# The second form of the attention keys, made on chip instead of loaded

## Chip, core and metric

The kernel runs on one core of a Trainium2 chip. The metric is the device time of one execution in microseconds (us); the median of the runs shown is compared. TensorE multiplies matrices, VectorE and ScalarE work elementwise, GpSimd does little in the stage at hand, and SyncE only issues transfers (DMA). All numbers are 32-bit floats. TensorE products that need full precision are made as three passes over a high and a low part of each operand (`product`, lines 51 to 53).

## What is computed

A recommendation tower over 1024 samples, with a complex-valued block inside. Two encoders give a real and an imaginary state of 4 positions by 512 features for each sample; queries, keys and values are projected from them, and 8 heads of 64 features attend over the 4 positions with the magnitude of a complex score. The part that matters here:

```python
ar = einsum('bhnd,bhmd->bhnm', qr, kr) + einsum('bhnd,bhmd->bhnm', qi, ki)
ai = einsum('bhnd,bhmd->bhnm', qi, kr) - einsum('bhnd,bhmd->bhnm', qr, ki)
mag = sqrt(ar ** 2 + ai ** 2 + 1e-08) * HD ** (-0.5)
w = softmax(mag, axis=-1)
out_r, out_i = w @ vr, w @ vi        # then Wo_r, Wo_i, and further stages
```

With the query stacked as (qr, qi) over 128 partitions, `ar` is its product with the keys in a first form (kr, ki), and `ai`, up to its sign, that with a second form (-ki, kr). Only the square of `ai` is used.

## The kernel before

The program is a sequence of stages, each with its own block of engine programs and a barrier between: `encoders`, `projections`, `attention`, `superposition`, `tower`. What passes from one stage to the next lies in DRAM. Samples go in 8 chunks of 128, that is 512 rows (sample and position) a chunk.

**Projections** (from line 710). For each chunk TensorE makes six groups of products (Q real and imaginary, K real and imaginary, V real and imaginary). ScalarE evicts the two Q groups to `stage_a` and stores them; VectorE evicts the K groups (L856) and V groups (L859) to `stage_d`, which SyncE stores (L773). After K imaginary ScalarE also writes its negative from `stage_d` to `stage_a` (L816) and stores that as kind 6 of the array `qkv`, 1024 KB a chunk; VectorE waits for this negation (`neg_out`) before the first V group overwrites `stage_d`.

**Attention** (from line 894). Per chunk:

- SyncE (`load`) waits until all four score pairs of the chunk before are done (`pair_done`), then issues 12 loads of 512 KB, each into 64 partitions: for each half of the heads (even, then odd) and each component, `q` (L960), the first form `kk[..., 0, :]` (L961) and the second form `kk[..., 1, :]` (L962). The second form is read from kind 6 (negated K imaginary) for partitions 0 to 63 and from kind 2 (K real) for partitions 64 to 127. Then it waits for the value products of the chunk before (`av_done`) and issues two loads of `v` of 1024 KB (L966).
- TensorE makes the scores in four pairs of heads, `HEADS` = (0, 2), (4, 6), (1, 3), (5, 7), 32 small matmuls each pair (L1134), into banks 0 to 3. Pairs 0 and 1 need the even half of the loads, pairs 2 and 3 the odd half (`q_landed`). Its order is written out by hand (`rest`): eight products of the output projection of the chunk before, then the scores with eight more of these products in between (after indices 4, 5, 7, 8, 10, 11, 13, 14), then the 16 products of the second component, then the value products (L1152). One such product is three matmuls (L51 to L53).
- VectorE masks and reduces each pair (L1054, L1058), then does the small softmax steps, spreads the weights (L1086, L1094), and after the value products takes the low part `o_lo` of each head's result (L1101).
- ScalarE takes the square root and the exponential (L1003, L1005), evicts the output projection and stores it (L1020), and takes the high part `o_hi` (L1012).

`chunks` runs `first(0)`, a hardware loop over chunks 1 to 7, and a tail. `kk`, `q` and `v` have one buffer each, so a chunk's loads can start only when the chunk before has read them. In chunk 0 the loads of the weights `w_o` stand behind those of `v` in SyncE's queue.

Of the kernel before, what the change touches and what calls it, by code (L numbers as in the profile page):

```python
# [14 lines left out]
P = 128  # L15
# [10 lines left out]
CH = TOK // P  # L26
# [683 lines left out]
def projections(nc, s_in, w_qkv, b_qkvT, b_v, qkv_out):  # L710


    with ExitStack() as ctx:  # L713
# [17 lines left out]
        s_hi_done, s_lo_done = m.sem("s_hi_done"), m.sem("s_lo_done")  # L731
        mm_done, act_out, dve_out, neg_out = m.sem("mm_done"), m.sem("act_out"), m.sem("dve_out"), m.sem("neg_out")
        act_stored, dve_stored = m.sem("act_stored"), m.sem("dve_stored")
# [44 lines left out]
        @block.scalar  # L778
        def _(act):
            act.sem_inc(act_out, AO)  # L780
            act.sem_inc(act_stored, ST)

            def high_s(c, buf):
                for comp in range(2):
                    act.wait_ge(s_landed[comp], c * 16 + 16)
                    for k in range(DT):
                        nc.scalar.activation(grouped(s_hi, buf, comp, k), by_group(s_raw[:, comp, k, :]), ACT.Copy).then_inc(s_hi_done, 1)

            def high_w(mat):
                act.wait_ge(w_landed[mat % 2], 16 * (mat // 2 + 1))  # L790
                for k in range(DT):
                    nc.scalar.activation(w_hi[:, mat, k, :], (stage_a, stage_d)[mat % 2][:, k, :], ACT.Copy).then_inc(w_hi_done, 1)

            high_w(0)
            high_s(0, 0)
            for mat in range(1, MATS):
                high_w(mat)
            act.wait_ge(b_landed, 32)
            act.wait_ge(w_lo_done, (MATS - 1) * DT)
            with act.Fori(0, CH // 2) as c2:  # L800
                for u in range(2):
                    c = act.snap(c2 * 2 + u)
                    for g in range(2):
                        act.wait_ge(mm_done, c * 6 + (g + 1 + MM))
                        act.wait_ge(act_stored, c * 48 + (16 * g + ST))
                        for f in range(4):
                            nc.scalar.activation(stage_a[:, f, :], banks[g][f][:], ACT.Identity,  # L807
                                                 bias=b_col[:, g, f:f + 1]).then_inc(act_out, 1)
                        act.wait_ge(act_out, c * 8 + (4 * g + 4 + AO))
                        act.dma_start(qkv_out[bass.ds(c, 1), g].rearrange("a p k j -> p (a k) j"), stage_a[:]).then_inc(act_stored, 16)  # L810
                    act.wait_ge(mm_done, c * 6 + MM)
                    high_s(c + 1, 1 - u)

                    act.wait_ge(dve_out, c * 16 + (8 + DO))
                    act.wait_ge(act_stored, c * 48 + (32 + ST))
                    nc.scalar.activation(stage_a[:], stage_d[:], ACT.Copy, scale=-1.0).then_inc(neg_out, 1)  # L816
                    act.wait_ge(neg_out, c + 1)
                    act.dma_start(qkv_out[bass.ds(c, 1), 6].rearrange("a p k j -> p (a k) j"), stage_a[:]).then_inc(act_stored, 16)
            act.wait_ge(act_stored, CH * 48 + ST)

        @block.vector
        def _(dve):
# [23 lines left out]
            with dve.Fori(0, CH // 2) as c2:  # L846
                for u in range(2):
                    c = dve.snap(c2 * 2 + u)
                    for g in range(4):
                        dve.wait_ge(mm_done, c * 6 + (g + 3 + MM))  # L850
                        dve.wait_ge(dve_stored, c * 64 + (16 * g + ST))
                        if g == 2:
                            dve.wait_ge(neg_out, c + 1)
                        for f in range(4):
# [39 lines left out]
def attention(nc, qkv_in, w_o, b_oT, attn_out):  # L894
# [5 lines left out]
    with ExitStack() as ctx:  # L900
# [34 lines left out]
        sum_done = m.sem("sum_done")  # L935
        spread_done, cleared = m.sem("spread_done"), m.sem("cleared")
        av_done, o_hi_done, o_lo_done = m.sem("av_done"), m.sem("o_hi_done"), m.sem("o_lo_done")
# [9 lines left out]
        def _(sp):  # L947
# [5 lines left out]
            def load(c, waits):  # L953
# [3 lines left out]
                for half in range(2):  # L957
                    for comp in range(2):
                        part = slice(64 * comp, 64 * comp + 64)
                        sp.dma_start(q[part, half::2, :], rows(c, comp, half)).then_inc(q_landed[half], 16)  # L960
                        sp.dma_start(kk[part, half::2, 0, :], rows(c, 2 + comp, half)).then_inc(q_landed[half], 16)  # L961
                        sp.dma_start(kk[part, half::2, 1, :], rows(c, (6, 2)[comp], half)).then_inc(q_landed[half], 16)  # L962
                if waits:
# [10 lines left out]

        def chunks(eng, first, rest, tail=None):

            first(0)
            with eng.Fori(1, CH) as c:
                rest(c)
            if tail:  # L980
                tail()

# [13 lines left out]
        def _(act):  # L996
# [17 lines left out]
            def outputs(c):  # L1014
                for comp in range(2):
                    act.wait_ge(wo_done, c * 2 + (comp + 1))
                    act.wait_ge(stored[comp], c * 16 + ST)
                    for f in range(4):
# [23 lines left out]
            chunks(act, first, rest, lambda: outputs(CH - 1))  # L1042
            for comp in range(2):
# [3 lines left out]
        def _(dve):  # L1047
# [55 lines left out]

            def whole(c):
# [12 lines left out]

            chunks(dve, first, whole)

        @block.tensor  # L1120
        def _(pe):
            def scores(c, between):

                for i, heads in enumerate(HEADS):
                    if i % 2 == 0:
                        pe.wait_ge(q_landed[heads[0] % 2], (c + 1) * (6 * 16))
                    if type(c) is not int:
                        pe.wait_ge(o_lo_done, c * 16 + (2 * i - 6))
# [12 lines left out]
            def values(c):  # L1141
                pe.wait_ge(v_landed, (c + 1) * 32)
                if type(c) is not int:
                    pe.wait_ge(out_done, c * 8 + 4)
                for hh in range(2):
                    pe.wait_ge(spread_done, c * 8 + (4 * hh + 4))
                    if hh and type(c) is not int:
                        pe.wait_ge(out_done, c * 8 + 8)
# [20 lines left out]
            def outputs(c, comp):  # L1169
                for k in range(DT):  # L1170
                    for f in range(4):
                        if comp and not k:

                            pe.wait_ge(masked_done, CH * 4 if type(c) is int else c * 4 + (4 + f + 1))
                        output(c, comp, k, f)
# [22 lines left out]

            def tail():
                outputs(CH - 1, 0)  # L1200
                outputs(CH - 1, 1)

            chunks(pe, first, rest, tail)


# [867 lines left out]
```

## Time and profile before

| | |
|---|---|
| median of 3 runs | 3092.93 us (3091.98 to 3097.76) |
| profiled execution | 3094.87 us, span of its records 3093.0 us |
| TensorE matmul, busy | 2735.9 us, 88% of the span |
| VectorE, busy | 1811.4 us, 59% |
| ScalarE, busy | 1096.2 us, 35% |
| projections | about 1532 to 1844 us of the span |
| attention | about 1844 to 2250 us |
| DMA | 497.40 MB, mean 161 GB/s |

Busy shares are means over stages with different limits, so the stage has to be read by itself. In the rows further down, a line of a group gives the source line, engine, operation, output and input tiles and shapes, the count, then busy time, mean duration, and the time the engine stood idle just before these instructions with what ended it. A timeline row gives its start and duration; a bracket at its end is the idle time before it and what released it. The clock column is the granted TensorE clock as a share of 2.4 GHz; the DMA share is the mean busy share of the 16 DMA engines.

### The profile page before, as it was taken

The numbers are of one execution on the slowest core, as the hardware profiler recorded it, in microseconds if no ns is written. First come the engines' busy times: TensorE is split into PE (matmuls) and PEld (weight loads), VectorE is DVE, ScalarE is ACT, GpSimd is POOL, SyncE is SP. The second block draws the span as 40 slices with busy tenths as digits, with TensorE's granted clock in tenths as the row PEclk, the third lists the DMA queues.
The fourth block names the chain that finished last, engine by engine and source line by source line (L and its number), as shares of the span: only waits on it lengthen the run. The fifth ranks groups of instructions, "written<-read, shape, count | busy, mean of one in ns | idle before, by whom it ended". The sixth has DMA issues, their size and how long they took to land. (4 is left out here: it accounts for less than half of the span.)

```text
span 3093.0 us, 36858 instructions
## 1 busy us (share of the span) xinstructions
PE 2735.9 (88%) x13688; PEld 2222.0 (72%) x13688; DVE 1811.4 (59%) x2235; ACT 1096.2 (35%) x1567; POOL 611.4 (20%) x533
## 2 busy tenths in 40 slices
PE   7999899999998999799999974888978777777788
PEld 6888688888886788688888863666756656555666
DVE  5477866653687667431222214655548999898254
ACT  3434453234334642231211112433443433344344
POOL 1120113021201021000000000000046666666100
PEclk9999899999999999899999987989989989888899
DMA  7974479887945597453333349999651111123331
GB/s 280 214 222 154 118 185 247 288 238 172 243 170 123 152 244 238 139 214 137 136 137 157 140 149 218 241 229 224 161 171 35 48 41 41 34 98 106 140 109 41
DMA packets 207206, 497.40 MB, mean 161 GB/s; under 512 B 20530, under 2 KB 88114, under 8 KB 193012
## 3 DMA queue, kind: packets, MB, share of 16 engines
q1 hardware_dynamic: 179040, 376.05, 38.4%
q0 software_dynamic: 20848, 71.65, 12.5%
q10 hardware_dynamic: 7204, 48.24, 3.8%
q8 instruction: 64, 1.05, 0.1%
q14 instruction: 50, 0.41, 0.0%
HBM read 372.15 MB, written 98.57 MB: 152 GB/s over the span
## 5 line engine op out<-in xcount | busy, mean ns | idle before, releaser
L51 PE MATMUL enc_acc<-enc_b_hi,enc_w_hi 128*128 128x512 f32 x1792 | 703.8, 393 | 47.6 <-DVE enc_w_lo L574 23.7
L53 PE MATMUL enc_acc<-enc_b_hi,enc_w_lo 128*128 128x512 f32 x1792 | 701.3, 391 | 0.0
L52 PE MATMUL enc_acc<-enc_b_lo,enc_w_hi 128*128 128x512 f32 x1792 | 701.3, 391 | 0.0
L574 DVE TENSOR_TENSOR enc_w_lo<-enc_w_raw,enc_w_hi 128x1024 fp32r<-128x1024 f32 x224 | 299.2, 1336 | 376.1 <-ACT enc_w_hi L454 376.1
L454 ACT ACTIVATE enc_w_hi<-enc_w_raw 128x1024 fp32r<-128x1024 f32 x224 | 236.7, 1058 | 596.0 <-PE enc_acc L53 494.2
L51 PEld LDWEIGHTS enc_acc<-enc_b_hi,enc_w_hi 128*128 128x128 f32 x1792 | 338.9, 189 | 122.8 <-issue 38.8
L52 PEld LDWEIGHTS enc_acc<-enc_b_lo,enc_w_hi 128*128 128x128 f32 x1792 | 339.0, 189 | 71.4 <-issue 1.0
L53 PEld LDWEIGHTS enc_acc<-enc_b_hi,enc_w_lo 128*128 128x128 f32 x1792 | 338.8, 189 | 70.4
L51 PE MATMUL sup_bank<-sup_w_hi,sup_a_hi 128*128 128x512 f32 x512 | 218.0, 426 | 116.2 <-POOL sup_a_lo L1374 95.1
L424 POOL DMA_DIRECT2D enc_w_raw<-in_w_enc x88 | 76.3, 868 | 814.7 <-DMA enc_w_raw<-in_w_enc 811.7
L51 PE MATMUL proj_acc<-proj_s_hi,proj_w_hi 128*128 128x512 f32 x512 | 200.4, 391 | 19.4 <-DVE proj_s_lo L831 19.4
L52 PE MATMUL sup_bank<-sup_w_lo,sup_a_hi 128*128 128x512 f32 x512 | 213.4, 417 | 0.0
L51 PEld LDWEIGHTS sup_bank<-sup_w_hi,sup_a_hi 128*128 128x128 f32 x512 | 105.3, 206 | 150.1 <-POOL sup_a_lo L1374 105.6
L856 DVE TENSOR_SCALAR proj_stage_d<-proj_acc,proj_b_col 128x512 f32<-128x512 f32 x64 | 43.6, 743 | 289.0 <-PE proj_acc L53 289.0
L53 PE MATMUL sup_bank<-sup_w_hi,sup_a_lo 128*128 128x512 f32 x512 | 212.6, 415 | 0.0
L52 PE MATMUL proj_acc<-proj_s_lo,proj_w_hi 128*128 128x512 f32 x512 | 200.1, 391 | 0.0
L53 PE MATMUL proj_acc<-proj_s_hi,proj_w_lo 128*128 128x512 f32 x512 | 199.9, 390 | 0.0
L592 DVE TENSOR_TENSOR enc_block<-enc_block,enc_acc 128x512 f32<-128x512 f32 x256 | 166.5, 680 | 11.6 <-PE enc_acc L53 11.6
L580 DVE TENSOR_TENSOR enc_b_lo<-enc_block,enc_b_hi 128x1024 fp32r<-128x1024 f32 x112 | 142.5, 1273 | 9.2 <-ACT enc_b_hi L472 9.2
L986 POOL MEMSET attn_mask<- 128x8 f32 x1 | 0.1, 104 | 673.5 <-POOLq L713 673.5
L807 ACT ACTIVATE proj_stage_a<-proj_acc,proj_b_col 128x512 f32<-128x512 f32 x64 | 38.8, 690 | 258.4 <-PE proj_acc L53 254.2
L1134 PE MATMUL attn_bank<-attn_kk,attn_q 128*32 128x64 f32 x2048 | 50.2, 249 | 88.3 <-DMA attn_kk<-qkv 88.2
(189 smaller groups left out, 4874.2 us busy)
## 6 DMA issues: line engine op xcount, KB each, us to landing
enc_w_raw<-in_w_enc SPq DMA_DIRECT2D x296, 512.0 KB, 4.7
enc_w_raw<-in_w_enc POOLq DMA_DIRECT2D x88, 512.0 KB, 7.5
qkv<-proj_stage_d SPq DMA_DIRECT2D x32, 1024.0 KB, 3.9
attn_kk<-qkv SPq DMA_DIRECT2D x64, 512.0 KB, 18.0
enc_block<-enc_block POOLq DMA_DIRECT2D x48, 512.0 KB, 12.9
qkv<-proj_stage_a ACTq DMA_DIRECT2D x24, 1024.0 KB, 3.9
proj_s_raw<-s SPq DMA_DIRECT2D x18, 1024.0 KB, 7.6
sup_a_raw<-attn SPq DMA_DIRECT2D x68, 256.0 KB, 3.2
```

The costliest lines, as they stand in the source:

```text
L51: nc.tensor.matmul(out, ah, bh, start=first, stop=False)
L52: nc.tensor.matmul(out, ah, bl, start=False, stop=False)
L53: return nc.tensor.matmul(out, al, bh, start=False, stop=last)
L424: nc.gpsimd.dma_start(in_slot(r), block_of(g, p, i, 1), accum_op=ALU.add).then_inc(raw_added[k % ADDS], 16)
L454: nc.scalar.activation(w_hi[:, n % WS], in_slot(raw_index(g, p, i)), ACT.Copy).then_inc(w_hi_done, 1)
L574: nc.vector.tensor_tensor(w_lo[:, n % WS], in_slot(raw_index(g, p, i)), w_hi[:, n % WS].bitcast(F32), ALU.subtract).then_inc(w_lo_done, 1)
L580: nc.vector.tensor_tensor(b_lo[:, n % SLOTS], two(g, B_OF[p][0], kp), b_hi[:, n % SLOTS].bitcast(F32), ALU.subtract).then_inc(b_lo_done, 1)
L592: nc.vector.tensor_tensor(c, c, banks[fg][f][:], op).then_inc(ev_dve, 1)
L807: nc.scalar.activation(stage_a[:, f, :], banks[g][f][:], ACT.Identity, bias=b_col[:, g, f:f + 1]).then_inc(act_out, 1)
L856: nc.vector.tensor_scalar(stage_d[:, f, :], banks[g % 2][f][:], b_col[:, 2 + g, f:f + 1], None, ALU.add).then_inc(dve_out, 1)
L986: nc.gpsimd.memset(mask[:], 0.0).then_inc(mask_done, 1)
L1134: mm = nc.tensor.matmul(banks[i][part, to].rearrange("p (w r) -> p w r", w=2), q[:, h, rows], kk[:, h, :, rows], start=True, stop=True)
```

## The change

The loads of the second form are taken out (eight issues of `q` and first form remain per chunk, and each half's semaphore is awaited at 4 x 16 in place of 6 x 16). Two functions make it from the first form: ScalarE's `negative` writes the negative of partitions 64 to 127 into partitions 0 to 63, VectorE's `repeat` copies partitions 0 to 63 into 64 to 127, each in four instructions a chunk, one per pair of heads, 64 partitions by 1024 elements. Both wait for the half's loads and for the pair of the chunk before that still reads the place. Both stand behind `values(c)` in their engine's order, for chunk c + 1; TensorE waits for both ahead of each pair. The last chunk is peeled off the loop, as nothing is to be prepared behind it. In the projections the negation, its store and VectorE's wait for it go.

```diff
@@ projections, scalar
-                    act.wait_ge(dve_out, c * 16 + (8 + DO))
-                    act.wait_ge(act_stored, c * 48 + (32 + ST))
-                    nc.scalar.activation(stage_a[:], stage_d[:], ACT.Copy, scale=-1.0).then_inc(neg_out, 1)
-                    act.wait_ge(neg_out, c + 1)
-                    act.dma_start(qkv_out[bass.ds(c, 1), 6].rearrange("a p k j -> p (a k) j"), stage_a[:]).then_inc(act_stored, 16)
@@ projections, vector
-                        if g == 2:
-                            dve.wait_ge(neg_out, c + 1)
@@ attention, sync
                         sp.dma_start(kk[part, half::2, 0, :], rows(c, 2 + comp, half)).then_inc(q_landed[half], 16)
-                        sp.dma_start(kk[part, half::2, 1, :], rows(c, (6, 2)[comp], half)).then_inc(q_landed[half], 16)
@@ attention, scalar
+            def negative(c):
+                for i, (h, _) in enumerate(HEADS):
+                    act.wait_ge(q_landed[h % 2], (c + 1) * (4 * 16))
+                    if type(c) is not int or c:
+                        act.wait_ge(pair_done, c * 4 + (i - 3))
+                    heads = slice(h, h + 3, 2)
+                    nc.scalar.activation(kk[0:64, heads, 1, :], kk[64:P, heads, 0, :], ACT.Copy, scale=-1.0).then_inc(negated, 1)
             def first(c):
+                negative(c)
                 magnitudes(c)
...
                 values(c)
                 act.wait_ge(w_lo_done, 2)
+                negative(c + 1)
             def rest(c):
                 magnitudes(c)
                 outputs(c - 1)
                 values(c)
+                negative(c + 1)
@@ attention, vector
+            def repeat(c):
+                for i, (h, _) in enumerate(HEADS):
+                    dve.wait_ge(q_landed[h % 2], (c + 1) * (4 * 16))
+                    if type(c) is not int or c:
+                        dve.wait_ge(pair_done, c * 4 + (i - 3))
+                    heads = slice(h, h + 3, 2)
+                    nc.vector.tensor_copy(kk[64:P, heads, 1, :], kk[0:64, heads, 0, :]).then_inc(repeated, 1)
+            def rest(c):
+                last(c)
+                repeat(c + 1)
             def first(c):
+                repeat(c)
                 scores(c)
...
                 values(c)
+                repeat(c + 1)
@@ attention, tensor, scores
-                        pe.wait_ge(q_landed[heads[0] % 2], (c + 1) * (6 * 16))
+                        pe.wait_ge(q_landed[heads[0] % 2], (c + 1) * (4 * 16))
+                    pe.wait_ge(negated, c * 4 + (i + 1))
+                    pe.wait_ge(repeated, c * 4 + (i + 1))
@@ chunks
-            with eng.Fori(1, CH) as c:
+            with eng.Fori(1, CH - 1) as c:
                 rest(c)
-            if tail:
-                tail()
+            last(CH - 1)
```

## Rows read from the trace of the kernel before

**Rows 1.** The page, costliest groups: busy us, mean ns, idle us before, what ended it.

```profile
L1134 PE MATMUL attn_bank<-attn_kk,attn_q 128*32 128x64 f32 x2048 | 50.2, 249 | 88.3 <-DMA attn_kk<-qkv 88.2
```

**Rows 2.** Waits of the attention stage: total us, times, longest us.

```profile
PE attn_bank L1134 <- DMA attn_kk<-qkv: 88.2, 9, 24.7
```

**Rows 3.** Busy us by stage: PE, PEld, DVE, ACT, POOL; then clock, DMA share, GB/s.

```profile
1532.00:1844.00 312.00, 305.29 (x1347) 252.44 (x1345) 76.17 (x120) 52.83 (x81) 0.00 (x0) 0.99 0.35 141
...
1979.00:2023.00 44.00, 37.17 (x416) 29.03 (x415) 25.20 (x42) 17.52 (x28) 0.00 (x0) 0.92 1.00 238
```

**Rows 4.** Timeline of SyncE's queue in attention: start us, us taken, issue.

```profile
1932.62 0.58 SPq L960 DMA_DIRECT2D attn_q<-qkv  x1
...
1977.97 0.56 SPq L960 DMA_DIRECT2D attn_q<-qkv  x1
...
2022.36 0.56 SPq L960 DMA_DIRECT2D attn_q<-qkv  x1
...
2038.71 3.38 SPq L962 DMA_DIRECT2D attn_kk<-qkv  x1
...
2158.27 0.56 SPq L960 DMA_DIRECT2D attn_q<-qkv  x1
```

**Rows 5.** Timeline of TensorE in one chunk: start us, us, line, count.

```profile
2002.01 1.32 PE L1134 MATMUL attn_bank<-attn_kk,attn_q 128*32 128x64 f32 x80
...
2013.54 0.66 PE L1134 MATMUL attn_bank<-attn_kk,attn_q 128*32 128x64 f32 x16 [6.55 <-DMA attn_kk<-qkv]
...
2018.97 0.65 PE L1134 MATMUL attn_bank<-attn_kk,attn_q 128*32 128x64 f32 x32
...
2020.47 0.43 PE L1134 MATMUL attn_bank<-attn_kk,attn_q 128*32 128x64 f32 x16
...
2021.72 0.43 PE L1134 MATMUL attn_bank<-attn_kk,attn_q 128*32 128x64 f32 x16
```

**Rows 6.** Timeline of chunk 0, TensorE and then VectorE.

```profile
1877.88 3.18 PE L1134 MATMUL attn_bank<-attn_kk,attn_q 128*32 128x64 f32 x128 [12.26 <-DMA attn_kk<-qkv]
...
1882.64 0.42 DVE L1065 TENSOR_TENSOR attn_square<-attn_score 128x256 f32<-128x256 f32 x1
```

**Rows 7.** DMA of 2044 to 2060, then issues in 2038 to 2039 (us to landing).

```profile
DMA packets 1589, 3.41 MB, mean 213 GB/s; under 512 B 95, under 2 KB 95, under 8 KB 1589
...
attn_kk<-qkv SPq DMA_DIRECT2D x2, 512.0 KB, 19.8
```

**Rows 8.** Busy time in slices of 1 us, columns as in rows 3.

```profile
2009.50:2010.50 1.00, 0.00 (x0) 0.00 (x0) 0.00 (x0) 0.00 (x0) 0.00 (x0) 0.81 1.11 221
...
2016.50:2017.50 1.00, 1.00 (x15) 0.64 (x7) 0.00 (x0) 0.00 (x0) 0.00 (x0) 0.78 1.02 213
```

**Rows 9.** Groups by form, projections: busy us, mean ns, idle us before.

```profile
L816 ACT ACTIVATE proj_stage_a<-proj_stage_d 128x2048 f32<-128x2048 f32 x8 | 15.4, 1921 | 134.0 <-DVE proj_stage_d L856 134.0
...
L859 DVE TENSOR_TENSOR proj_stage_d<-proj_acc,proj_bv_row 128x512 f32<-128x512 f32 x64 | 39.7, 683 | 93.9 <-PE proj_acc L53 93.9
```

**Rows 10.** Timeline of SyncE's queue at the end of the projections.

```profile
1840.06 0.33 SPq L773 DMA_DIRECT2D qkv<-proj_stage_d  x1
```

**Rows 11.** Groups by form, nearest rows for the new operations: busy us, mean ns.

```profile
L454 ACT ACTIVATE enc_w_hi<-enc_w_raw 128x1024 fp32r<-128x1024 f32 x224 | 236.7, 1058 | 596.0 <-PE enc_acc L53 494.2 <-DVE enc_w_raw L569 95.4 <-DMA enc_w_raw<-in_w_enc 6.3
...
L574 DVE TENSOR_TENSOR enc_w_lo<-enc_w_raw,enc_w_hi 128x1024 fp32r<-128x1024 f32 x224 | 299.2, 1336 | 376.1 <-ACT enc_w_hi L454 376.1
...
L1600 DVE TENSOR_SCALAR sup_cos<-sup_cos 128x384 f32<-128x384 f32 x64 | 19.7, 347 | 0.0
...
L619 DVE TENSOR_SCALAR enc_block<-enc_block 128x512 f32<-128x512 f32 x4 | 1.7, 427 | 0.1
```

**Rows 12.** Timeline of the same chunk, VectorE and then ScalarE.

```profile
1999.76 4.29 DVE L1101 TENSOR_TENSOR attn_o_lo<-attn_bank,attn_o_hi 64x512 fp32r<-64x512 f32 x6
...
2001.80 1.28 ACT L1003 ACT_TABLE_LOAD   x1
```

**Rows 13.** Timeline of TensorE at the end of chunk 0.

```profile
1901.39 0.50 PE L51 MATMUL attn_bank<-attn_o_hi,attn_w_hi 128*128 128x512 f32 x1 [1.71 <-DVE attn_o_lo L1101]
```

More of the change, by code:

```diff
@@ L731, in projections @@
         s_hi_done, s_lo_done = m.sem("s_hi_done"), m.sem("s_lo_done")
-        mm_done, act_out, dve_out, neg_out = m.sem("mm_done"), m.sem("act_out"), m.sem("dve_out"), m.sem("neg_out")
+        mm_done, act_out, dve_out = m.sem("mm_done"), m.sem("act_out"), m.sem("dve_out")
         act_stored, dve_stored = m.sem("act_stored"), m.sem("dve_stored")
@@ L804, in _ @@
                         act.wait_ge(mm_done, c * 6 + (g + 1 + MM))
-                        act.wait_ge(act_stored, c * 48 + (16 * g + ST))
+                        act.wait_ge(act_stored, c * 32 + (16 * g + ST))
                         for f in range(4):
@@ L812, in _ @@
                     high_s(c + 1, 1 - u)
-                    act.wait_ge(dve_out, c * 16 + (8 + DO))
-                    act.wait_ge(act_stored, c * 48 + (32 + ST))
-                    nc.scalar.activation(stage_a[:], stage_d[:], ACT.Copy, scale=-1.0).then_inc(neg_out, 1)
-                    act.wait_ge(neg_out, c + 1)
-                    act.dma_start(qkv_out[bass.ds(c, 1), 6].rearrange("a p k j -> p (a k) j"), stage_a[:]).then_inc(act_stored, 16)
-            act.wait_ge(act_stored, CH * 48 + ST)
+            act.wait_ge(act_stored, CH * 32 + ST)
         @block.vector
@@ L935, in attention @@
         sum_done = m.sem("sum_done")
-        spread_done, cleared = m.sem("spread_done"), m.sem("cleared")
+        spread_done, cleared, negated, repeated = m.sem("spread_done"), m.sem("cleared"), m.sem("negated"), m.sem("repeated")
         av_done, o_hi_done, o_lo_done = m.sem("av_done"), m.sem("o_hi_done"), m.sem("o_lo_done")
@@ L973, in _, with chunks @@
                 load(c, True)
-        def chunks(eng, first, rest, tail=None):
+        def chunks(eng, first, rest, last):
             first(0)
-            with eng.Fori(1, CH) as c:
+            with eng.Fori(1, CH - 1) as c:
                 rest(c)
-            if tail:
-                tail()
+            last(CH - 1)
         @block.gpsimd
@@ L1040, in rest, with last @@
                 values(c)
-            chunks(act, first, rest, lambda: outputs(CH - 1))
+                negative(c + 1)
+            def last(c):
+                magnitudes(c)
+                outputs(c - 1)
+                values(c)
+                outputs(c)
+            chunks(act, first, rest, last)
             for comp in range(2):
@@ L1102, in values, with last @@
                                                 o_hi[to, comp, h // 2, :].bitcast(F32), ALU.subtract).then_inc(o_lo_done, 1)
-            def whole(c):
+            def repeat(c):
[5 more added lines that the diff above has]
+                    nc.vector.tensor_copy(kk[64:P, heads, 1, :], kk[0:64, heads, 0, :]).then_inc(repeated, 1)
+            def last(c):
                 scores(c)
@@ L1116, in first @@
                 values(c)
-            chunks(dve, first, whole)
+                repeat(c + 1)
+            chunks(dve, first, rest, last)
         @block.tensor
@@ L1125, in scores @@
                     if i % 2 == 0:
-                        pe.wait_ge(q_landed[heads[0] % 2], (c + 1) * (6 * 16))
-                    if type(c) is not int:
+                        pe.wait_ge(q_landed[heads[0] % 2], (c + 1) * (4 * 16))
+                    pe.wait_ge(negated, c * 4 + (i + 1))
+                    pe.wait_ge(repeated, c * 4 + (i + 1))
+                    if type(c) is not int or c:
                         pe.wait_ge(o_lo_done, c * 16 + (2 * i - 6))
@@ L1142, in values @@
                 pe.wait_ge(v_landed, (c + 1) * 32)
-                if type(c) is not int:
+                if type(c) is not int or c:
                     pe.wait_ge(out_done, c * 8 + 4)
@@ L1146, in values @@
                     pe.wait_ge(spread_done, c * 8 + (4 * hh + 4))
-                    if hh and type(c) is not int:
+                    if hh and (type(c) is not int or c):
                         pe.wait_ge(out_done, c * 8 + 8)
@@ L1172, in outputs @@
                         if comp and not k:
-                            pe.wait_ge(masked_done, CH * 4 if type(c) is int else c * 4 + (4 + f + 1))
+                            pe.wait_ge(masked_done, CH * 4 if type(c) is int and c == CH - 1 else c * 4 + (4 + f + 1))
                         output(c, comp, k, f)
@@ L1197, in rest, with last @@
                 values(c)
[L1199 to L1203, printed above, removed]
+            def last(c):
+                rest(c)
+                outputs(c, 0)
+                outputs(c, 1)
+            chunks(pe, first, rest, last)
 def superposition(nc, attn_in, w_int, ids, tables, sup_out, xT, w_top, top_out):
```

## The prediction

> **What bounds the kernel now.** I read the profile in this order. First the page's costliest groups: of all the matmul groups, the small score product at L1134 stands out with 88.3 us of idle time before it, released by the DMA that fills `kk` [rows 1]. Then the list of waits of the attention stage: that wait comes 9 times, 88.2 us in all, the longest 24.7 [rows 2]. Then the busy time by stage [rows 3]: in the projections TensorE is busy 305.29 of 312 us with DMA at 0.35, so nothing there waits for a transfer; in a chunk of attention the DMA share is 1.00 and TensorE is busy 37.17 of 44 us. So attention is bound by its loads, and only attention.
>
> The timeline of one chunk shows where. I call T0 the moment the last score pair of a chunk is done; SyncE then issues the next chunk's 12 loads of `q` and `kk`, and its first issue marks T0. T0 falls at 1932.62, 1977.97, 2022.36, ... 2158.27 [rows 4], so five chunks take 225.65 us, 45.13 us each. In the chunk that starts at T0 = 1977.97, the first score matmul is at 2002.01 (T0 + 24.0), pairs 0 and 1 with three filler products end 6.55 us before 2013.54, at 2007.0, and pair 2 waits until 2013.54, where the odd heads' loads land; the pairs end at T0' = 2022.36 [rows 5]. Two stalls of the nine are chunk 0's (24.7 and 12.26 us [rows 2, 6]); the other seven sum to 51.3 us, 7.3 each.
>
> **What is removed.** Four of the 12 `q`/`kk` loads of each chunk, 512 KB (0.524 MB) each. While nothing but loads moves, the rate is 213 GB/s [rows 7], so 2.46 us a load and 29.5 for twelve. The twelfth load is issued at 2038.71 and lands 19.8 us later, at 2058.5 [rows 4, 7], which is T0 + 36.1; the 6.6 us over 29.5 are the start and the two stores of `attn` that run among the loads. With eight loads the second half lands by T0 + 19.7 + 6.6 = T0 + 26.3, the first (four loads) by T0 + 16.4, and `v` (1024 KB twice, 9.8 us) by T0 + 36.1. Pair 2 was late by 7.3 us; after the change its data is there 9.8 us earlier, so this stall goes.
>
> A second thing goes with it. In that stall the granted clock fell, around 2009.9, from 1.00 to 0.50 (2.4 to 1.2 GHz) and came back around 2017, some 3 us after the matmuls had resumed [rows 8]. At the full level 16 score matmuls with one filler product take 1.25 us and 32 take 1.50 [rows 5]; pairs 2 and 3 are 3 of the one, 2 of the other and a last 0.36, so 7.1 us, against 2022.36 - 2013.54 = 8.8 now. That returns 1.7 us a chunk.
>
> In the projections ScalarE's negation (8 x 1921 ns [rows 9]) and its eight 1 MB stores go. VectorE's evictions at L859 wait for TensorE alone, 93.9 us [rows 9], so its dropped wait on `neg_out` is never the last one. The stage ends behind the last store of V at 1840.06 [rows 10], not behind the negation, whose input is ready two column groups earlier. I take 0. SyncE's per-chunk queue is shorter by four issues; they are in the load count.
>
> **What is added.** Per chunk four ScalarE negations 64x1024 and four VectorE copies 64x1024, SBUF to SBUF, each queued behind that engine's `values(c)` and ahead of its next score or magnitude work. ScalarE: 128x1024 takes 1058 ns [rows 11]; free size sets it, so I take 1.06. VectorE has no plain copy in the trace. Nearest from above: two-input subtract 128x1024, 1336 ns. Nearest from below: one-input operation 128x384 at 347 ns and 128x512 at 427 ns [rows 11], which goes on to 0.75 us at 1024. The copy has one input, so 0.75; range 0.65 to 1.34. (The Trainium skill, VectorE: DVE Perf Modes, section The perf-mode tier table, gives 1227 ns for an fp32 SBUF copy of 2048 elements, twice the rate of a two-input operation; from it I would estimate 0.69 us here, 0.06 less a chunk, and no run here shows a copy yet.)
>
> Is it beside other work? ScalarE ends `values` at 2001.8 and then only loads a table for its next work, which comes after T0' [rows 12], so its first negation ends at T0 + 24.9 and its fourth at T0 + 28: the fourth pair needs it at T0 + 35, hidden. VectorE ends `o_lo` at 1999.76 + 4.29 = 2004.05 = T0 + 26.1 [rows 12], 2 us after TensorE already wanted pair 0. Now TensorE must wait for the first copy: pair 0 starts at T0 + 26.1 + 0.75 + 0.1 = T0 + 26.95 in place of T0 + 24.0. This new wait of 2.95 us is on the path; behind it on TensorE stand the scores, the filler products and everything after. The other copies end at T0 + 29.2 at the latest, before pair 2 is wanted at T0 + 31.9. VectorE's own masks start at 29.2 in place of 26.1; four of them with their reductions need 5.7 us, and TensorE delivers the last pair at T0 + 39, so VectorE catches up and the softmax starts at the old distance from T0. The added wait instructions of TensorE, two a pair, I put at 0 to 0.3 us a chunk, 0.1 in the sum (included above).
>
> **The sum.** New chunk: 26.95 + 5.0 (pairs 0, 1) + 7.1 = 39.05 us, against 45.13: 6.1 less. Between T0 of chunk 1 (1932.62) and of chunk 7 are six chunks: 36.5 us. The DMA queue needs about 36 us of each, so it is no longer the bound, by 3 us only. Start: chunk 0's second half lands after eight loads rather than 12, 1877.88 - 9.84 = 1868.0; copies of pairs 2 and 3 to 1869.5. Here VectorE, which stands at the copies until the second half has landed, has all four masks still ahead, 5.7 us, so its squares start at 1875.3 against 1882.64 [rows 6]: 7.3 gained. `w_o` lands 9.8 earlier, so w_lo is not held back by it, and `o_lo` of chunk 0 ends at about 1902.2, 7.8 earlier; the first copy for chunk 1 follows, its pair 0 starts at 1903.0, its odd loads land at 1903.5 and their forms by 1905, in time for pair 2 at 1907.9, so T0 of chunk 1 is 1903.0 + 12.1 = 1915.1 in place of 1932.6: 17.5 gained, the stall of chunk 1 included. After the last scores nothing differs. Total 17.5 + 36.5 = 54. The profiled execution took 3094.87 us (span 3093.0), so 3041 for it; the median of the three runs shown, 3092.93, is 2 lower, so 3039.
>
> **Rivals.** (a) The clock falls in the new wait too. For it: in the old stall the level dropped about 3 us after the last matmul, and the new wait is 2.95 us. Against: the 1.71 us wait at 1901.39 [rows 13] left it at 1.00, and matmuls stand close on both sides of the new one. Price: between 1.7 us (as pairs 2 and 3 show) and 3.5 us a chunk over seven chunks, 12 to 25 us: about 3056. A rule stands beside this: by the Trainium skill (TensorE: Matmul & The Clock Gate, section What's actually happening) the throttled state is the default and activity releases it, and the trace agrees in that the level returned only after matmuls had run again.
> (b) The loads are less short than their bytes say: the second half lands after T0 + 30.8 (pair 2 at 31.9 less one negation). From there each us costs one. With half of the saving, landing at T0 + 31.2, it costs under 1 us a chunk, but the first chunk gains 9 less: about 3052.
> (c) Slower. If the landing time is not set by the number of these loads at all, but by what else is in the queue, the second half still lands at T0 + 36.1, and now a negation (1.06) lies between landing and pair 2. The chunk is 36.1 + 1.1 + 8.8 = 46.0, 0.9 more seven times, and the first chunk 1 to 2 more: about 3101. It decides from a landing past T0 + 35. Against it: the loads land one behind the other at about 2.5 us each with the DMA share at 1.0.
> (d) The copies at the two-input price: pair 0 at T0 + 27.5, chunk 0.6 longer, about 3044; within the forecast.
>
> **Chances and range.** Forecast with (d) 0.77, (a) 0.12, (b) 0.07, (c) 0.02, and 0.02 for a total within 0.2% (6 us) of before, which is about what a measurement of this kernel can tell from no change. Faster 0.96, same 0.02, slower 0.02. The forecast's own bounds are 3034 (copies at 0.65, chunk 0 gaining its full 9.8) to 3046 (copies at 1.34, waits at 0.3). To hold 8 in 10 and let in most of (a) and (b): 3032 to 3060.
>
> **What the new profile would show.** Right: L1134's idle time in chunk 0 at some 28 us (its releaser the DMA or the form made behind it) and none on the DMA later; in its place about 20 us of TensorE waiting on VectorE's copy; T0 to T0 about 39 us; clock 1.00 through the chunks; DMA share about 0.9. Wrong: a DMA wait ahead of pair 2 in every chunk (b, c), a clock of 0.50 after pair 0 (a), copies over 1 us (d), masks that end later after T0 than now, or a change in the projections' 312 us.

## The result, and the profile after

| | before | changed |
|---|---|---|
| median | 3093.11 us (4 runs, 3091.98 to 3097.76) | 3054.82 us (4 runs, 3051.89 to 3056.84) |
| ratio | | 0.9873, 95% interval 0.9856 to 0.989 |
| both again, with the later experiments | 3096.0 us (7 runs) | 3048.6 us (4 runs), ratio 0.984, 0.9823 to 0.9856 |
| profiled execution | 3094.87 us | 3051.89 us |
| first load of attention to first of the next stage | 405.7 us | 366.5 us |
| T0 to T0 | 45.13 us | 40.78 us |

The kernel is 1.3 to 1.6% faster, 38 to 47 us. The likeliest value forecast was 54 us. T0, as in the prediction, is the moment the last score pair of a chunk is done. The two profiled executions differ by 43.0 us. Attention makes 39.2 of it; 2.1 were there when the projections' first product started (1312.4 and 1310.3), before any changed instruction, and 1.7 come after attention, in stages that the change does not touch.

The new instructions in the changed kernel's groups by form (line, engine, operation, shapes, count, busy us, mean ns, idle us before and its releaser):

```profile
L1120 DVE COPY attn_kk<-attn_kk 64x1024 f32<-64x1024 f32 x32 | 20.2, 683 | 27.6 <-DMA attn_kk<-qkv 27.4
...
L1025 ACT ACTIVATE attn_kk<-attn_kk 64x1024 f32<-64x1024 f32 x32 | 31.7, 1046 | 71.2 <-DMA attn_kk<-qkv 71.0
```

The copy takes 683 ns, the negation 1046 ns. The list of waits of its attention stage (total us, times, longest us) has these where [rows 2] had 88.2 us on the DMA:

```profile
PE attn_bank L1160 <- ACT attn_kk L1025: 34.2, 4, 20.9
...
PE attn_bank L1160 <- DVE attn_kk L1120: 14.8, 5, 3.0
```

No wait of TensorE on the loads themselves is left. 20.9 and 7.4 us of the 34.2 are chunk 0's two waits, now released by the form made behind the load; the other seven, 2.97 us each, stand ahead of pair 0 in chunks 1 to 7. The profile puts two of these seven down to ScalarE, because TensorE waits for both engines there and the last event wins; the times below and an experiment further down show that VectorE's copy is the late one. T0 in SyncE's queue, as in [rows 4]:

```profile
1916.31 0.58 SPq L953 DMA_DIRECT2D attn_q<-qkv  x1
...
1957.07 0.56 SPq L953 DMA_DIRECT2D attn_q<-qkv  x1
...
2120.22 0.56 SPq L953 DMA_DIRECT2D attn_q<-qkv  x1
```

Five chunks take 203.9 us, 40.78 each. Busy time of these five chunks (PE, PEld, DVE, ACT, POOL; clock, DMA share, GB/s), against 0.92 and 1.00 in [rows 3]:

```profile
1916.30:2120.20 203.90, 187.72 (x2081) 147.78 (x2081) 140.47 (x226) 107.34 (x160) 0.00 (x0) 0.96 0.83 206
```

The transfers have come off the bound: share 0.83. The eighth load, issued at 1962.30, lands 20.5 us later, as the DMA view of 1962 to 1963 shows, so at T0 + 25.7:

```profile
attn_kk<-qkv SPq DMA_DIRECT2D x1, 512.0 KB, 20.5
```

One chunk, timelines of TensorE and then VectorE, to be held against [rows 5, 12]:

```profile
1980.74 0.39 PE L53 MATMUL attn_bank<-attn_o_hi,attn_w_lo 128*128 128x512 f32 x1
1984.10 2.34 PE L1160 MATMUL attn_bank<-attn_kk,attn_q 128*32 128x64 f32 x80 [2.97 <-ACT attn_kk L1025]
...
1987.81 0.43 PE L1160 MATMUL attn_bank<-attn_kk,attn_q 128*32 128x64 f32 x16
...
1971.65 11.49 DVE L1110 TENSOR_TENSOR attn_o_lo<-attn_bank,attn_o_hi 64x512 fp32r<-64x512 f32 x16 [2.45 <-ACT attn_o_hi L1003]
1983.18 2.49 DVE L1120 COPY attn_kk<-attn_kk 64x1024 f32<-64x1024 f32 x4
```

VectorE ends `o_lo` at 1983.14, its first copy runs to 1983.87 (ScalarE, whose four negations start at 1980.90, has long done the first), and pair 0 starts at 1984.10, which is T0 + 27.0. But the 80 matmuls that took 1.32 us in [rows 5] take 2.34, and the way from pair 0's first matmul to the 16 matmuls after the first filler product is 3.71 us here; in [rows 5] it is 2.2 (5.0 for pairs 0 and 1, less one piece of 1.50 and one of 1.25). The slices of 2 us say why:

```profile
1982.00:1984.00 2.00, 0.00 (x0) 0.00 (x0) 1.94 (x4) 2.00 (x3) 0.00 (x0) 1.00 1.00 209
1984.00:1986.00 2.00, 1.90 (x73) 1.91 (x77) 1.67 (x3) 1.98 (x2) 0.00 (x0) 0.54 1.04 219
1986.00:1988.00 2.00, 2.00 (x33) 1.23 (x27) 1.38 (x2) 0.16 (x1) 0.00 (x0) 0.60 1.06 223
1988.00:1990.00 2.00, 2.00 (x53) 1.37 (x46) 0.22 (x1) 0.00 (x0) 0.00 (x0) 1.00 1.00 211
```

The granted clock is 1.00 in the wait, 0.54 and 0.60 in the 4 us after it, and 1.00 again. In this chunk it fell as the 2.97 us wait ended. It fell in all seven chunks, but not at one distance from the wait: 0.5 us before pair 0 in chunk 1, and 0.7 us after pair 0 had started in chunk 7:

```profile
2147.28 1.74 PE L1160 MATMUL attn_bank<-attn_kk,attn_q 128*32 128x64 f32 x80 [2.99 <-DVE attn_kk L1120]
...
2147.00:2148.00 1.00, 0.72 (x52) 0.75 (x56) 1.00 (x3) 0.98 (x3) 0.00 (x0) 1.00 1.05 221
2148.00:2149.00 1.00, 1.00 (x44) 0.83 (x33) 0.97 (x3) 1.00 (x1) 0.00 (x0) 0.51 1.05 217
```

The projections, by the first group of their products (count, duration in ns, first and last start), before and then changed:

```profile
L51 PE MATMUL proj_acc<-proj_s_hi,proj_w_hi x512: 389/389/795, 1312.4 to 1814.7; 128*128 128x512 f32 x171
...
L51 PE MATMUL proj_acc<-proj_s_hi,proj_w_hi x512: 389/389/796, 1310.3 to 1812.6; 128*128 128x512 f32 x171
```

From the first of these products to attention's first load it is 532.3 us before and 532.4 us in the changed kernel, so the stage has the same length.

### The profile page after: what moved, and what is told of

Read it like the earlier page. It is cut to its first block and busy times, and to the rows that moved or that the text cites. A ratio compares the mean times of both kernels' runs of the same rounds, so it can differ in the third digit from the quotient of the medians.

```text
span 3050.1 us, 36851 instructions
## 1 busy us (share of the span) xinstructions
PE 2730.2 (90%) x13688; PEld 2220.9 (73%) x13688; DVE 1831.1 (60%) x2267; ACT 1111.9 (36%) x1591; POOL 609.5 (20%) x533
## 5 line engine op out<-in xcount | busy, mean ns | idle before, releaser
L51 PEld LDWEIGHTS enc_acc<-enc_b_hi,enc_w_hi 128*128 128x128 f32 x1792 | 338.8, 189 | 121.5 <-issue 38.9
L1501 ACT ACTIVATE sup_g<-sup_cos,sup_strength 128x128 f32<-128x128 f32 x128 | 52.8, 483 | 206.0 <-DVE sup_cos L1627 205.3
```

Source lines behind the costliest of these rows:

```text
L51: nc.tensor.matmul(out, ah, bh, start=first, stop=False)
L1501: nc.scalar.activation(g[:, j, :], pair(i, j), ACT.Identity, bias=strength[:, j, j:j + 1], scale=strength[:, i, j:j + 1]).then_inc(g_begun, 1)
```

## The experiments

After these traces the theory is this: the loads' cost is gone as computed, and the new cost is the place of the first copy, behind VectorE's last `o_lo`, in two parts, a 2.97 us wait and a clock that falls because of it. The rivals: that pair 0 is slow for another reason; that the DMA queue is the bound by now; that ScalarE's negation is as late as the copy; and that the projections had a part in it. The first four kernels were timed together, then the other four, each set with the kernel before beside it, so the ratios are compared. The nearest rows of code are shown; `...` marks code left out.

### TensorE kept busy in the wait

```diff
+                    if type(c) is not int or c:
+                        pe.wait_ge(o_lo_done, c * 16 + (2 * i - 6))
+                        if i == 0:
+                            for _ in range(9):
+                                nc.tensor.matmul(banks[0][:], w_hi[:, 0, 0, 0:P], o_hi[:, 0, 0, :], start=True, stop=True)
                     pe.wait_ge(negated, c * 4 + (i + 1))
                     pe.wait_ge(repeated, c * 4 + (i + 1))
-                    if type(c) is not int or c:
-                        pe.wait_ge(o_lo_done, c * 16 + (2 * i - 6))
```

> The changed kernel, but TensorE makes nine 128x512 matmuls into bank 0 (whose content the first score pair then overwrites) between its eighth filler product and its wait for the negation and the copy of pair 0. They leave the output as it is and lie inside the 2.97 us wait, 2.0 us at full clock. Theory (the price beyond the wait is the clock, which falls because TensorE stands idle there): the wait row shrinks to about 0.9 us, the granted clock stays at 1.00 through pairs 0 and 1, pair 0 still starts at T0 + 26.95, T0 to T0 falls from 40.8 to 39.1 us, and the time by 1.6 x 7 = 11 us, to about 3043. Rival (pair 0's slow start has another cause, such as the fetch of just written keys): T0 to T0 stays at 40.8 or grows, 3055 or more.

Median 3040.33 us, ratio 0.9819 (0.9803 to 0.9835). Its timeline of TensorE, a slice of its busy time, and its T0:

```profile
2017.02 2.20 PE L1155 MATMUL attn_bank<-attn_o_hi,attn_w_hi 128*128 128x512 f32 x9
2020.06 1.41 PE L1163 MATMUL attn_bank<-attn_kk,attn_q 128*32 128x64 f32 x80 [0.84 <-DVE attn_kk L1120]
...
2020.00:2022.00 2.00, 1.94 (x83) 1.75 (x83) 1.97 (x4) 1.98 (x3) 0.00 (x0) 1.00 0.92 186
...
1914.57 0.58 SPq L953 DMA_DIRECT2D attn_q<-qkv  x1
...
2110.91 0.56 SPq L953 DMA_DIRECT2D attn_q<-qkv  x1
```

The nine matmuls fill 2 us and 0.84 us of waiting is left. The clock reads 1.00, here and throughout chunks 1 to 7, and the 80 matmuls take 1.41 us. T0 to T0 is 39.27 us, 1.51 less than in the changed kernel. Pair 0 itself starts no earlier; work that computes nothing has made the kernel faster. So the price beyond the wait is the clock.

### The first two forms among the heads

```diff
 scalar, values(c)
+                    if h in (4, 5) and not (type(c) is int and c == CH - 1):
+                        negative(c + 1, (h - 4,))
 vector, values(c)
+                    if h in (4, 5) and not (type(c) is int and c == CH - 1):
+                        repeat(c + 1, (h - 4,))
 both, first and rest
-                negative(c + 1)
-                repeat(c + 1)
+                negative(c + 1, (2, 3))
+                repeat(c + 1, (2, 3))
```

> The changed kernel with the forms of pairs 0 and 1 made inside values(c), on both engines: pair 0's behind head 4, pair 1's behind head 5; those of pairs 2 and 3 stay behind values(c). Theory (the whole new cost is the first copy's place at the end of VectorE's values, plus the clock that falls in that wait): the copy for pair 0 ends at T0 + 22.5, before TensorE wants it, pair 0 starts at T0 + 24.1, no wait, clock 1.00, T0 to T0 about 36.2 us, 4.6 less in seven chunks, 32 us in all: about 3023. Rival 1 (the DMA queue is the bound by now, as it needs about 34 to 36 us a chunk and the second half lands at T0 + 26.3): waits for the odd loads come back and the chunk stays at 38 or more, 3037 or more. Rival 2 (copies among the heads delay o_lo and with it the filler products): waits of TensorE on o_lo of 1 us and more a chunk, 3031 or more.

Median 3020.62 us, ratio 0.9757 (0.974 to 0.9773), the fastest kernel of this study. TensorE, T0, and the busy time of five chunks:

```profile
2006.97 1.42 PE L1166 MATMUL attn_bank<-attn_kk,attn_q 128*32 128x64 f32 x80
...
1910.22 0.58 SPq L953 DMA_DIRECT2D attn_q<-qkv  x1
...
2091.97 0.56 SPq L953 DMA_DIRECT2D attn_q<-qkv  x1
...
1910.20:2092.00 181.80, 180.41 (x2081) 142.17 (x2081) 140.84 (x226) 108.16 (x160) 0.00 (x0) 1.00 0.93 231
```

Pair 0 starts with no bracket of idle time, that is, with no wait. The clock is 1.00 throughout, and TensorE is busy 180.41 of 181.8 us. T0 to T0 is 36.35 us, 4.43 below the changed kernel: 2.9 for the wait, 1.5 for the clock. The odd loads are no bound at this length either, with a DMA share of 0.93.

### Only the copies among the heads

```diff
 vector, values(c)
+                    if h in (4, 5) and not (type(c) is int and c == CH - 1):
+                        repeat(c + 1, (h - 4,))
...
 vector, first and rest
-                repeat(c + 1)
+                repeat(c + 1, (2, 3))
```

> As the kernel above, but only VectorE's copies of pairs 0 and 1 are moved into values(c); ScalarE's negations stay behind its values(c). Theory: VectorE's place is most of the cost; ScalarE's first negation ends at T0 + 24.9, so pair 0 starts at T0 + 25.1, a wait of about 1 us remains, now released by ScalarE, the clock does not fall, T0 to T0 about 37.3, 3.5 less in seven chunks: about 3030. Rival (the negation is as late as the copy): the wait stays near 3 us and the time near 3055.

Median 3028.38 us, ratio 0.9781 (0.9764 to 0.9798). TensorE, a slice behind the wait, and T0:

```profile
2011.15 1.41 PE L1163 MATMUL attn_bank<-attn_kk,attn_q 128*32 128x64 f32 x80 [0.91 <-ACT attn_kk L1025]
...
2012.00:2014.00 2.00, 2.00 (x56) 1.37 (x45) 1.91 (x4) 1.00 (x2) 0.00 (x0) 1.00 1.05 223
...
1911.34 0.57 SPq L953 DMA_DIRECT2D attn_q<-qkv  x1
...
2098.16 0.56 SPq L953 DMA_DIRECT2D attn_q<-qkv  x1
```

The wait is 0.91 us and its releaser is now ScalarE; the clock stays at 1.00 behind it, in every chunk. T0 to T0 is 37.36 us, 1.01 more than with both forms among the heads: here the wait costs its own length and nothing on top. With the wait of 2.97 us the cost was 4.43. VectorE's order was two thirds of the delay, ScalarE's the last microsecond.

### The projections as before

```diff
 projections
+                    act.wait_ge(dve_out, c * 16 + (8 + DO))
+                    act.wait_ge(act_stored, c * 48 + (32 + ST))
+                    nc.scalar.activation(stage_a[:], stage_d[:], ACT.Copy, scale=-1.0).then_inc(neg_out, 1)
+                    act.wait_ge(neg_out, c + 1)
+                    act.dma_start(qkv_out[bass.ds(c, 1), 6].rearrange("a p k j -> p (a k) j"), stage_a[:]).then_inc(act_stored, 16)
...
+                        if g == 2:
+                            dve.wait_ge(neg_out, c + 1)
```

> The changed kernel with the projections of the kernel before, that is with the eight negations, their 1 MB stores and VectorE's wait for them kept, though nothing reads what they store. Theory: nothing in the projections waited for these, so 0 us: the time is that of the changed kernel within 0.1% and TensorE has no new idle time in the stage. Rival (the negation or its stores cost the projections time, and the 2 us by which attention starts earlier in the changed kernel's trace are theirs): the time is 2 us or more above the changed kernel's.

Median 3050.41 us, ratio 0.9848 (0.9832 to 0.9864), between the changed kernel's two ratios, so no cost above it can be seen. The first group of products in the projections, and T0:

```profile
L51 PE MATMUL proj_acc<-proj_s_hi,proj_w_hi x512: 389/389/796, 1311.0 to 1813.3; 128*128 128x512 f32 x171
...
1913.44 0.58 SPq L960 DMA_DIRECT2D attn_q<-qkv  x1
...
2117.46 0.56 SPq L960 DMA_DIRECT2D attn_q<-qkv  x1
```

This attention begins at 1843.37, 532.4 us after the stage's first product, as in the changed kernel; T0 to T0 is 40.80. The projections had no part in it. The 2 us by which attention began earlier in the changed kernel's first trace were there at 1310.3 already.

### The changed kernel again

> The changed kernel once more, on the chip of the runs beside it, to have its time next to theirs and a second trace. Theory: T0 to T0 40.8 us again, with the 2.97 us wait ahead of pair 0 and a granted clock of 0.50 over part of pairs 0 and 1 in every chunk; time within 0.15% of 3055 by the ratio to the kernel before (0.9873). The start of attention is where the first trace missed its sum by 1.7 us, with w_o landing 41.3 us after the first load; if that is an accident of one execution, it lands nearer 38.5 us here.

Median 3048.6 us, ratio 0.984 (0.9823 to 0.9856), a little faster against the kernel before than the first time. The expectation of 0.9873 within 0.15% was missed; the intervals of the two meet at 0.9856. T0, and TensorE in chunks 1 and 2:

```profile
1915.06 0.58 SPq L953 DMA_DIRECT2D attn_q<-qkv  x1
...
2119.09 0.56 SPq L953 DMA_DIRECT2D attn_q<-qkv  x1
...
1902.73 1.41 PE L1160 MATMUL attn_bank<-attn_kk,attn_q 128*32 128x64 f32 x80 [2.98 <-DVE attn_kk L1120]
...
1942.09 2.36 PE L1160 MATMUL attn_bank<-attn_kk,attn_q 128*32 128x64 f32 x80 [2.97 <-DVE attn_kk L1120]
```

T0 to T0 is 40.81 us again. After the same wait the clock held in chunk 1 (80 matmuls in 1.41 us) and fell in chunk 2 (2.36) and in the five after it. The kernel above, whose attention is the same, did likewise: it held in chunk 1 and fell in the other six. `w_o` lands 40.4 us after the first load (at 1843.52), not near 38.5.

### The loads gone, nothing in their place

```diff
-                        sp.dma_start(kk[part, half::2, 1, :], rows(c, (6, 2)[comp], half)).then_inc(q_landed[half], 16)
+                        if not waits:
+                            sp.dma_start(kk[part, half::2, 1, :], rows(c, (6, 2)[comp], half)).then_inc(q_landed[half], 16)
...
-                        pe.wait_ge(q_landed[heads[0] % 2], (c + 1) * (6 * 16))
+                        pe.wait_ge(q_landed[heads[0] % 2], (c + 1) * (4 * 16) + 2 * 16)
```

This is the kernel before, without the second form of chunks 1 to 7: their imaginary scores use chunk 0's, so its output is not the reference's. The work of every engine but the queue is unchanged.

> The kernel before, with the loads of the second form left out from chunk 1 on and nothing made in their place, so chunks 1 to 7 compute their imaginary scores with chunk 0's second form. It is the price of the loads alone. Theory: the odd loads land at T0 + 26, ahead of the 29.0 at which pair 2 is wanted, no stall, clock 1.00, pair 0 starts at T0 + 24.0, T0 to T0 36.2 us against 45.1; chunk 0 as before. Gain 12 + 6 x 8.9 = 65 us, about 3029. Together with the changed kernel's 40.8 it would price the forms in their place at 4.6 us a chunk. Rival (the loads are not worth their bytes): a wait on the odd loads remains and the chunk is 38 us or more, 3040 or more.

Median 3028.18 us, ratio 0.9775 (0.9759 to 0.9792). T0, and pair 0 of chunk 2:

```profile
1921.03 0.58 SPq L960 DMA_DIRECT2D attn_q<-qkv  x1
...
2102.46 0.56 SPq L960 DMA_DIRECT2D attn_q<-qkv  x1
...
1945.03 1.32 PE L1135 MATMUL attn_bank<-attn_kk,attn_q 128*32 128x64 f32 x80
```

T0 to T0 is 36.29 us. No wait on a load is left and the clock stays at 1.00. Of the old 45.13, the four loads and the clock that fell with their stall were thus 8.84. The forms made among the heads come to 36.35, so they are free there; at the place that the change gives them they cost 4.5 of the 8.84.

### The copy loaded, the negation made

```diff
                         sp.dma_start(kk[part, half::2, 0, :], rows(c, 2 + comp, half)).then_inc(q_landed[half], 16)
+                        if comp:
+                            sp.dma_start(kk[part, half::2, 1, :], rows(c, 2, half)).then_inc(q_landed[half], 16)
...
 vector
-                repeat(c + 1)
 tensor
-                        pe.wait_ge(q_landed[heads[0] % 2], (c + 1) * (4 * 16))
+                        pe.wait_ge(q_landed[heads[0] % 2], (c + 1) * (5 * 16))
...
-                    pe.wait_ge(repeated, c * 4 + (i + 1))
```

> The changed kernel with the plain copy of K real (partitions 64 to 127 of the second form) loaded again in place of VectorE's copy; ScalarE's negation stays. Ten loads a chunk in place of eight, no VectorE work. Theory (2.46 us a load, and each us of lateness past the wanted time counts one): pair 0 starts behind the negation at T0 + 25.1, the odd loads land at T0 + 31.2, pair 2 starts at T0 + 32.4 in place of the wanted 30.2, so a 2.2 us stall on the load moves behind pair 1 and T0 to T0 is 39.5; chunk 0 and its neighbour give back 5 to 8 us. Total about 3052, the changed kernel within 5 us. Rival (the DMA queue sets the chunk now, by throughput: 10 loads, v and the stores need 41 us): T0 to T0 41 us or more, 3062 or more.

Median 3058.56 us, ratio 0.9876 (0.9859 to 0.9892): 10 us above the changed kernel beside it, where I had expected it within 5. T0, TensorE in chunk 4, and the clock in slices of 1 us:

```profile
1923.23 0.58 SPq L953 DMA_DIRECT2D attn_q<-qkv  x1
...
2005.99 0.56 SPq L953 DMA_DIRECT2D attn_q<-qkv  x1
...
2127.86 0.56 SPq L953 DMA_DIRECT2D attn_q<-qkv  x1
...
2031.02 1.37 PE L1157 MATMUL attn_bank<-attn_kk,attn_q 128*32 128x64 f32 x80 [0.96 <-ACT attn_kk L1027]
...
2037.89 0.44 PE L1157 MATMUL attn_bank<-attn_kk,attn_q 128*32 128x64 f32 x16 [1.85 <-ACT attn_kk L1027]
...
2039.00:2040.00 1.00, 1.00 (x11) 0.35 (x13) 0.00 (x0) 1.00 (x1) 0.00 (x0) 0.50 0.95 201
```

The waits fell where expected, 0.96 us ahead of pair 0 and 1.85 ahead of pair 2, which starts at T0 + 31.9. But behind the second the clock is at 0.50, and pairs 2 and 3 take until the next T0 at 2046.7, 8.8 us in place of 7.1, so T0 to T0 is 40.93 rather than 39.5. The rival's 41 for a queue bound by its throughput is as near, but it needs waits on the load longer than computed; this one is 1.85 us against a computed 2.2, and the time past it is the slow matmuls. (In chunk 2 the wait was 3.31 us, and that chunk took 42.0.) In chunks 3 to 6 the clock fell around the end of the second wait, of 1.66 to 1.91 us, about 6 us after one of 0.92 to 0.96. The single wait of 0.91 above did not bring it down; whether it takes both waits or the second alone, no run separates. The chunks make under 1 us of the 10; the rest is chunk 0: T0 of chunk 1 comes 81.3 us after the first load, against 71.5 beside it.

### The old kernel, kept busy in its stall

```diff
+                    if type(c) is not int:
+                        pe.wait_ge(o_lo_done, c * 16 + (2 * i - 6))
+                        if i == 2:
+                            for _ in range(26):
+                                nc.tensor.matmul(banks[2][:], w_hi[:, 0, 0, 0:P], o_hi[:, 0, 0, :], start=True, stop=True)
                     if i % 2 == 0:
                         pe.wait_ge(q_landed[heads[0] % 2], (c + 1) * (6 * 16))
-                    if type(c) is not int:
-                        pe.wait_ge(o_lo_done, c * 16 + (2 * i - 6))
```

> The kernel before, with 26 matmuls 128x512 into bank 2 (then overwritten by pair 2) ahead of TensorE's wait for the odd loads, 5.8 us at full clock, inside the 6.4 to 7.6 us stall; the output stays as it is. It asks what of the old chunk was clock and what was the transfer. Theory (pairs 2 and 3 ran 1.7 us long because the clock had fallen in the stall): the clock stays at 1.00, pairs 2 and 3 take 7.1 us in place of 8.8, T0 to T0 falls from 45.1 to 43.4 and the time by 12 us, ratio 0.996. Rival (the old chunk is bound by the throughput of the DMA queue, 16 loads and stores at a share of 0.98 to 1.00, so time given back by TensorE is taken by a longer stall): T0 to T0 stays at 44.5 or more, a gain of 4 us or less.

Median 3085.31 us, ratio 0.9958 (0.9941 to 0.9975). T0, and TensorE at pair 2:

```profile
1933.89 0.58 SPq L960 DMA_DIRECT2D attn_q<-qkv  x1
...
1979.71 0.56 SPq L960 DMA_DIRECT2D attn_q<-qkv  x1
...
2151.64 0.56 SPq L960 DMA_DIRECT2D attn_q<-qkv  x1
...
2008.52 6.09 PE L1129 MATMUL attn_bank<-attn_o_hi,attn_w_hi 128*128 128x512 f32 x26
2015.26 0.43 PE L1137 MATMUL attn_bank<-attn_kk,attn_q 128*32 128x64 f32 x16 [0.64 <-DMA attn_kk<-qkv]
```

T0 to T0 is 43.55 us on average, 1.58 less. That average hides two kinds of chunk. In the first of the five, as in chunk 1 before it, the clock fell all the same, 0.1 us before pair 2, near the end of a wait of 2.15 us that the matmuls had left, and this chunk took 45.8 us. In the other four it held, and they took 42.98 each. In these four TensorE needs 7.36 us from pair 2's first matmul to T0; the five chunks of the kernel before needed 8.8 to 10.0, on average 9.26. So where the clock holds it gives back 1.9 us of the 8.84, and the other 6.9 are the transfer. Pair 2 starts at T0 + 35.9 on average in both kernels. The old chunk thus waited for the landing time of the odd loads and not for the queue's throughput, or the stall would have grown by what TensorE gave back.

## Why the prediction was right, and where it missed

**The loads.** Right in size. Landing at T0 + 26.3 was computed and T0 + 25.7 measured; the stall ahead of pair 2 is gone in all seven chunks; without loads and forms the chunk is 36.29 us against a computed 24.0 + 12.1. Taking the old loads' rate for the new ones held, and rivals (b) and (c) are out.

**The clock given back behind the old stall.** 1.7 us a chunk was computed, from one chunk; 1.58 is the measured average with the stall filled, 1.9 where the clock held. The term is right to 0.2 us.

**The forms.** 1.06 us against 1.05, and 0.75 against 0.68 for the copy; rival (d) is out. (The estimate from the Trainium skill, VectorE: DVE Perf Modes, section The perf-mode tier table, was 0.69; the trace's 683 ns agrees.) The wait was computed as 2.95 us with pair 0 at T0 + 26.95; measured are 2.97 and T0 + 27.0.

**The step that failed** is the sum's next one, "26.95 + 5.0 (pairs 0, 1) + 7.1": it runs pairs 0 and 1 at full clock behind the new wait. They ran at 0.50 for some 3 us in all seven chunks of the first trace, so that the chunk was 40.78 and not 39.05. That is rival (a), given 0.12. Its mechanism came true and its price, 1.7 to 3.5 us a chunk, was met at the low end: 1.73 against the computed chunk, 1.51 by filling the wait.

No row of the kernel before shows that 2.95 us is short enough. In the chunk of [rows 8] the clock fell at 2010.12 (the 0.81 is the mean of 2009.50 to 2010.50), not "around 2009.9": 3.1 us after the last matmul, a margin of 0.15 us from one chunk. What came differs from the old stalls in kind. In those seven the clock fell 3.1 to 4.8 us after the last matmul, always within the stall. In the new waits it fell 2.4 to 3.7 us after it, and in five of the seven chunks matmuls were already running again. The step took for granted that their return keeps the clock.

Nor does length alone decide. In the changed kernel's first trace a wait of 2.96 us at the end of chunk 0 left the clock at 1.00, and that of 2.97 us ahead of pair 0, 7 us later, did not:

```profile
1893.23 0.50 PE L51 MATMUL attn_bank<-attn_o_hi,attn_w_hi 128*128 128x512 f32 x1 [2.96 <-DVE attn_o_lo L1110]
```

What sets these two apart is open.

**Luck.** Rival (a)'s total, 3056, is the nearest to the 3054.8 measured, but it agrees by more than its mechanism: about 12 us are the clock, and some 4 more are the start and the last chunk, below, which (a) did not contain. By the ratio measured the second time the kernel stands at 3044, nearer to the forecast's 3039. With the wait filled, the ratio of 0.9819 makes 3037 of the 3093 before, next to 3039: with the clock held, the rest of the sum is right.

**The start and the end.** From the first load to T0 of chunk 1 the sum had 70.4 us. The changed kernel's two traces have 73.6 and 71.5; some 1.6 us of the first is chunk 1's clock, which held in the second. The kernel with the projections as before, whose attention is the same, has 70.1, so the term was right and these traces differ among themselves. Chunk 0's squares came where computed (30.1 us after the first load; 30.6), but `w_o` landed late, and with it `w_lo`, `o_lo` and the first copy. In the changed kernel's first trace, ScalarE's first work on `w_o`, and TensorE in the last chunk:

```profile
1883.98 3.71 ACT L1033 ACTIVATE attn_w_hi<-attn_stage 128x2048 fp32r<-128x2048 f32 x2 [8.50 <-DMA attn_stage<-in_w_o]
...
2156.44 0.24 PE L1160 MATMUL attn_bank<-attn_kk,attn_q 128*32 128x64 f32 x1 [0.91 <-issue]
```

The sum had `w_o` land 9.8 us earlier than before, at 37.6 us after the first load; it was 41.3, and 40.4 in the second trace, but 38.9 with the projections as before and 38.6 with the wait filled, on the same loads. Why it varies is not settled. The last chunk has one gap of 0.91 us marked "issue", in the code peeled off the loop; in the second trace it is 1.48, and gaps of 1.2 and 1.3 us stand there in three of the other peeled kernels. The three kernels whose last chunk is in the loop have none there. So the gap goes with the peeling, though no run undid the peeling alone. "After the last scores nothing differs" was right (47.3 us against 47.4); this microsecond lies ahead of them.

**The projections.** Zero, as taken: 532.3 us before and 532.4 with the change.

**The signs.** The profile after shows what was named for a right forecast, 28.3 us of waits in chunk 0, 20.7 us ahead of pair 0 and a DMA share of 0.83 ("about 0.9"), but for the two that hang on the clock: T0 to T0 at 39 and a clock of 1.00.

## What to carry to other kernels

When a stall is traded for a shorter one, price the new one at its length and then ask what the clock does behind it: here 0.9 us cost 1.0, 2.97 cost 4.4. A wait is not safe because it is 0.15 us shorter than the idle time after which a row shows the clock falling. Place short preparatory work where its engine has room ahead of the moment at which the consumer wants it; behind the last link of the producer's chain it is fully exposed, though that engine idles for long stretches elsewhere. The same instructions in another order gave another 26 to 36 us by the ratios.

## What the runs showed that I had not expected

TensorE's clock fell around the end of a 2.97 us wait in all seven chunks of one trace, in five of them after the matmuls had started again. It held through a wait of the same length in one chunk of a second trace of the same kernel, and through one of 2.96 us at the end of chunk 0. With a wait of 0.96 us and one of 1.85 us 6 us later, with matmuls between, it fell, though a single wait of 0.91 us left it at 1.00. (The Trainium skill, TensorE: Matmul & The Clock Gate, section What's actually happening, holds that the lower level is the default and that activity lifts it; the traces agree in that filling the 2.97 us wait with matmuls kept it at 1.00 in all seven chunks.) And nine matmuls a chunk whose result is overwritten made the kernel faster, by 11 us if the chunks are added up (7 x 1.51, an estimate).
